# A three-layer relational graph network: source rows of the counting stage from a product of digit codes, and a reordered start

## The diff under test

The source row of an edge with low bits `s = 16 a + b` is one where `s` equals the column `s' = 16 a' + b'`. The change writes `1 - (a-a')^2 - (b-b')^2` as a product of four numbers of the edge, `a`, `b`, `a^2 + b^2` and 1, with four rows of a fixed pattern of the columns, `2a'`, `2b'`, -1 and `1 - a'^2 - b'^2`. It is one where the two agree and at most zero elsewhere, so a ReLU makes the row. TensorE makes this product for two groups at once (a batch) in two matmuls, one for each half of a group, each of 32 rows and 256 columns, where the pattern's zeros choose the two groups among eight; ScalarE makes all four rows of a batch with one ReLU over 125x512. VectorE makes the edge codes and the pattern ahead of the counts, and twelve DMAs put the codes four to a place across partitions.

Besides: x is loaded by ScalarE's queue beside the edges; ScalarE normalises all ten node tiles with a ReLU of scale and bias, in the place of VectorE and GpSimd; the maximum of the root matrix comes from one reduction over a whole load instead of seven; GpSimd makes the low half of the unturned features; the first root tile is computed whole before the counts, and the other six stand beside the counts in six rounds each after four leading rounds; the last of the five steps that zero `counts` comes after the input layout.

```diff
+BATCH = 2
+BATCHES = GROUPS // BATCH
+CODES = 4
+PLACES = P // CODES
+PLACED = (GP + PLACES - 1) // PLACES
+DIGIT = 16
+PATTERN_SUBS = LO_ROW // CODES
...
 ROUNDS = GROUPS // RING
-ROOT_ROUNDS = 5
-LEAD = ROUNDS - T[0] * ROOT_ROUNDS
+ROOT_ROUNDS = 6
+LEAD = ROUNDS - (T[0] - 1) * ROOT_ROUNDS
...
         ring_src = flat_ih[:, RING * SUBS * WIN_COLS:RING * SUBS * (WIN_COLS + P)].rearrange(
-            "p (s u c) -> p s u c", s=RING, u=SUBS)
+            "p (b u s c) -> p b u s c", b=RING // BATCH, u=SUBS, s=BATCH)
...
-        assert used + 10 <= RELS * N
-        src_squares = part[0:SUB, 0:RING * P // 2].bitcast(F16).rearrange("p (s c) -> p s c", s=RING)
+        used += 10
+        pattern = flat_i[:, used:used + PATTERN_SUBS * P // 2].bitcast(F16)
+        used += PATTERN_SUBS * P // 2
+        assert used <= RELS * N
+        HALF_SUBS = HALVES * SUBS * SUB
+        codes = [late[:, NODE_TILES * IN_CH + a * HALF_SUBS // 2:NODE_TILES * IN_CH + (a + 1) * HALF_SUBS // 2].bitcast(F16)
+                 for a in range(PLACED - 1)] + [spare[:, 0:HALF_SUBS]]
+        feats = flat_a[0:GP, 12 * HE:14 * HE].bitcast(F16).rearrange("p (f i) -> p f i", f=CODES)
+        digit_hi, digit_lo = rows_of(11).bitcast(I32), rows_of(14).bitcast(I32)
...
-        def root_bank(t, c):
-            return trio[:, 0, c] if t % 2 == 0 else (pair[:, 0], pair[:, 1], trio[:, 1, 2])[c]
         def emb_bank(o):
-            return (root_bank(o, 0) if o < T[0] else pair[:, o % 2])[0:EMB_COLS, 0:P]
+            return (trio[:, 1, 2] if o < T[0] else pair[:, o % 2])[0:EMB_COLS, 0:P]
+        def batch_rows(b):
+            half, p = b * BATCH // GP, b * BATCH % GP
+            quarter, place = p % PLACES // PATTERN_SUBS * LO_ROW, p % PATTERN_SUBS
+            place_codes = codes[p // PLACES][quarter:quarter + LO_ROW].rearrange("p (h u i) -> p h u i", h=HALVES, u=SUBS)[:, half]
+            return place_codes, pattern[quarter:quarter + LO_ROW, place * P:(place + BATCH) * P]
+        def batch_bank(b):
+            return pair[0:SUB, b % 2].rearrange("p (u c) -> p u c", u=SUBS)
...
@@ -396,32 +432,38 @@
             for a, arr in enumerate((dst, src, edge_type)):
                 sp.dma_start(ed[:, a], arr.rearrange("(h p i) -> p h i", h=HALVES, p=GP)
                              ).then_inc(edges_in, 16)
-            for r in [at + n for at in (0, LO_ROW) for n in range(TYPES)]:
-                sp.dma_start(type_i[r:r + 1, :], node_type.rearrange("(a n) -> a n", a=1)
-                             ).then_inc(small_in, 16)
             sp.dma_start(emb, node_emb).then_inc(small_in, 16)
             for l in range(LAYERS):
                 sp.dma_start(bias_rows[FIRST[l]:FIRST[l] + T[l], :],
                              bias[l].rearrange("(t p) -> t p", p=P)).then_inc(small_in, 16)
-            sp.dma_start(x_sb[:, 0:X_FIRST, :],
-                         x[0:X_FIRST * P, :].rearrange("(j p) c -> p j c", p=P)).then_inc(x_first_in, 16)
-            sp.dma_start(x_sb[:, X_FIRST:NODE_TILES - 1, :],
-                         x[X_FIRST * P:FULL_ROWS, :].rearrange("(j p) c -> p j c", p=P)).then_inc(x_in, 16)
-            sp.dma_start(x_sb[0:LAST_ROWS, NODE_TILES - 1, :], x[FULL_ROWS:N, :]).then_inc(x_in, 16)
+            for r in [at + n for at in (0, LO_ROW) for n in range(TYPES)]:
+                sp.dma_start(type_i[r:r + 1, :], node_type.rearrange("(a n) -> a n", a=1)
+                             ).then_inc(types_in, 16)
+            sp.wait_ge(x_first_in, 16)
+            sp.dma_start(root_rows.rearrange("p (k e) -> p k e", k=ROW_TILES),
+                         w_root1.rearrange("(k p) e -> p k e", p=P)).then_inc(root_rows_in, 16)
             sp.dma_start(type_n[:, 0:NODE_TILES - 1], node_type[0:FULL_ROWS].rearrange("(j p) -> p j", p=P),
-                         allow_slow_non_contiguous=True).then_inc(small_in, 16)
+                         allow_slow_non_contiguous=True).then_inc(nodes_in, 16)
             sp.dma_start(type_n[0:LAST_ROWS, NODE_TILES - 1:NODE_TILES],
-                         node_type[FULL_ROWS:N].rearrange("(p a) -> p a", a=1)).then_inc(small_in, 16)
+                         node_type[FULL_ROWS:N].rearrange("(p a) -> p a", a=1)).then_inc(nodes_in, 16)
+            sp.wait_ge(coded, 1)
+            for a in range(PLACED):
+                n = min(PLACES, GP - a * PLACES)
+                for f in range(CODES):
+                    sp.dma_start(codes[a][f:f + CODES * (n - 1) + 1:CODES, :], feats[a * PLACES:a * PLACES + n, f, :]
+                                 ).then_inc(codes_in, 16)
...
             def fill_rows(q, l, m, kt):
+                sp.wait_ge(raw_used, q - 1)
+                sp.dma_start(raw0[q % 2][:, 0:T[l] * P], mats[l][m][kt * P:(kt + 1) * P, :]).then_inc(raw_in[q % 2], 16)
+            def fill_block(q, m, t):
                 if q >= 2:
                     sp.wait_ge(raw_used, q - 1)
-                sp.dma_start(raw0[q % 2][:, 0:T[l] * P], mats[l][m][kt * P:(kt + 1) * P, :]).then_inc(raw_in[q % 2], 16)
-            def fill_block(q, m, t):
-                sp.wait_ge(raw_used, q - 1)
                 sp.dma_start(raw0[q % 2].rearrange("p (k e) -> p k e", k=ROW_TILES),
                              mats[0][m][:, t * P:(t + 1) * P].rearrange("(k p) e -> p k e", p=P)
                              ).then_inc(raw_in[q % 2], 16)
@@ -432,8 +474,6 @@
                     n = 2 * ROW_TILES * (turn - 1) + 2 * t + i
                     fill_rows(next_fill(turn, t, i), 1, n % MATS, n // MATS)
-            for kt in range(ROW_TILES):
-                fill_rows(scan_fill(0, kt), 0, RELS, kt)
             for t in range(T[0]):
                 fill_block(own_fill(0, t), RELS, t)
...
-            pool.wait_ge(stats_ready, 1)
-            for j in range(DVE_NORMS, NODE_TILES):
-                normalise(pool, j).then_inc(x_normed, 1)
-            for n in range(2, JOINS + 1):
+            join(2)
+            for j in range(NODE_TILES):
+                rows = P if j < NODE_TILES - 1 else LAST_ROWS
+                pool.wait_ge(h0n_hi, j + 1)
+                pool.tensor_tensor(h0n[0:rows, 1, j, :], x_sb[0:rows, j, :], h0n[0:rows, 0, j, :],
+                                   ALU.subtract).then_inc(h0n_lo, 1)
...
         @block.scalar
         def _(act):
+            act.dma_start(x_sb[:, 0:X_FIRST, :],
+                          x[0:X_FIRST * P, :].rearrange("(j p) c -> p j c", p=P)).then_inc(x_first_in, 16)
+            act.dma_start(x_sb[:, X_FIRST:NODE_TILES - 1, :],
+                          x[X_FIRST * P:FULL_ROWS, :].rearrange("(j p) c -> p j c", p=P)).then_inc(x_in, 16)
+            act.dma_start(x_sb[0:LAST_ROWS, NODE_TILES - 1, :], x[FULL_ROWS:N, :]).then_inc(x_in, 16)
             for a in range(4):
                 act.wait_ge(keys_turned, a + 1)
-                nc.scalar.activation(keys_t[:, a], trio[0:SUB, a % 2, a // 2, 0:SUBS * GROUPS].rearrange(
+                nc.scalar.activation(keys_far[:, a - 1] if a else keys_t, trio[0:SUB, a % 2, a // 2, 0:SUBS * GROUPS].rearrange(
                     "p (u g) -> p u g", u=SUBS), ACT.Copy).then_inc(keys_kept, 1)
...
-            for j in range(0, NODE_TILES, ZERO_TILES):
-                zero_counts(j)
-            act.wait_ge(var_ready, 1)
-            nc.scalar.activation(std, var_eps, ACT.Sqrt).then_inc(std_ready, 1)
-            def high_node(j):
-                rows = P if j < NODE_TILES - 1 else LAST_ROWS
-                nc.scalar.activation(h0n[0:rows, 0, j, :], x_sb[0:rows, j, :], ACT.Relu).then_inc(h0n_hi, 1)
-            act.wait_ge(x_normed, NODE_TILES)
-            for k in range(FULL):
-                high_node(k)
-                act.wait_ge(h0_ready, k + 1)
-                for c, (c0, cw) in enumerate(H0_CHUNKS):
-                    last = nc.scalar.activation(h_a[:, 0, k, c0:c0 + cw], trio[:, k % 2, c, 0:cw],
-                                                ACT.Relu)
-                last.then_inc(h0_hi, 1)
-            for j in range(FULL, NODE_TILES):
-                high_node(j)
...
-            def source_square(g, slot):
-                nc.scalar.activation(src_squares[:, slot, :], iota_h[0:SUB, 0:P], ACT.Square, scale=-1.0,
-                                     bias=keys_t[:, 1, 0, bass.ds(g, 1)]).then_inc(src_squared, 1)
-            def source_row(g, slot):
-                act.wait_ge(src_squared, g + 1)
-                act.wait_ge(group_counted, g + RING_CREDIT - RING + 1)
-                nc.scalar.activation(ring_src[0:SUB, slot, 0, :], src_squares[:, slot, :], ACT.Relu, scale=-1.0,
-                                     bias=one[0:SUB]).then_inc(src_hot, 1)
-            def evict_round(it, between=None, ahead=True):
+            for j in range(0, NODE_TILES - ZERO_TILES, ZERO_TILES):
+                zero_counts(j)
+            act.wait_ge(var_ready, 1)
+            nc.scalar.activation(std, var_eps, ACT.Sqrt).then_inc(std_ready, 1)
+            act.wait_ge(stats_ready, 1)
+            for j in range(NODE_TILES):
```

(299 more changed lines are left out.)

103 lines of the change are left out of this document (44 added, 59 removed).

## The computation

```python
h = maximum(layernorm(x), 0)                          # x: 1250 x 768, f32
h = concatenate([h, node_emb[node_type]], axis=-1)    # 1250 x 896
for w_rel, w_root, bias in the three layers:          # 896 -> 896 -> 768 -> 768
    xw  = einsum('nd,rde->rne', h, w_rel)             # 3 relations
    msg = xw[edge_type, src]                          # 40000 edges
    count = segment_sum(one_hot(edge_type, 3), dst, 1250)
    inv = where(count > 0, 1 / maximum(count, 1), 0)
    agg = segment_sum(msg * inv[dst, edge_type][:, None], dst, 1250)
    h = relu(agg + h @ w_root + bias)
out = x + h                                           # 1250 x 768, f32
```

## Where the time went without the edit

| | |
|---|---|
| time, median of 3 runs | 1600.87 us (1600.8 to 1604.04) |
| the profiled execution's own time | 1599.61 us |
| its span | 1597.9 us |
| granted TensorE clock, mean over the span | 0.974 |
| TensorE matmul (PE) busy | 1484.9 us, 93% |
| VectorE (DVE) busy | 791.1 us, 50% |
| ScalarE (ACT) busy | 415.8 us, 26% |
| GpSimd (POOL) busy | 15.8 us, 1% |

### Its profile

The page is one execution under the profiler, slowest core; times in us unless marked ns, Lnnn a source line. Parts: engine busy times, 40 slices in busy tenths (PEclk is TensorE's granted clock), DMA queues, the critical chain, the costliest instruction groups (busy, mean ns, idle before and its releaser), DMA issues.

```text
span 1597.9 us, 25103 instructions
## 1 busy us (share of the span) xinstructions
PE 1484.9 (93%) x8518; PEld 841.4 (53%) x8518; DVE 791.1 (50%) x1644; ACT 415.8 (26%) x854; POOL 15.8 (1%) x25
## 2 busy tenths in 40 slices
PE   1377878999999999999999999999999999999997
PEld 1223434555555555555555555555555555556564
DVE  6788887546636654863333433333434232333313
ACT  4479987111111012222021211111120201111110
POOL 0200000000000000000000000000000000000000
PEclk9759999999999999999999999999999999999998
DMA  4200000224123321202020202020201112020100
GB/s 132 73 20 24 14 23 13 71 72 120 60 73 104 107 71 35 81 21 83 3 86 17 68 20 66 20 66 20 82 1 56 37 35 65 7 71 16 29 16 16
DMA packets 97184, 79.64 MB, mean 50 GB/s; under 512 B 5062, under 2 KB 85588, under 8 KB 97120
## 3 DMA queue, kind: packets, MB, share of 16 engines
q1 hardware_dynamic: 89440, 74.99, 15.6%
q10 hardware_dynamic: 7680, 3.84, 0.9%
HBM read 74.79 MB, written 3.84 MB: 49 GB/s over the span
## 4 chain that ended last, share of the span: by engine, by line
PE 88%; DVE 5%; ACT 3%; issue 2%; DMA 1%; POOL 1%; DVEq 1%; SPq 0%; ACTq 0%
PE trio L1496 24%; PE pair L1470 24%; PE trio L1349 14%; PE trio L1411 12%; PE trio L1488 8%; PE trio L1313 2%; DVE inv L904 1%; PE pair L1349 1%; ACT counts L545 1%; PE trio L1401 1%; DVE counts L910 1%; PE trio L1355 1%; DMA h_b<-in_node_type_dram 1%; POOL late L388 1%; DVE h_a L887 1%
## 5 line engine op out<-in xcount | busy, mean ns | idle before, releaser
L1496 PE MATMUL trio<-counts,late 128*128 (+4 forms) x2160 | 382.5, 339 | 0.0
L1496 PEld LDWEIGHTS trio<-counts,late 128*128 (+2 forms) x2160 | 211.1, 98 | 169.0
L1349 PE MATMUL trio<-h_a,w_split 128*128 128x416 f16 (+1 forms) x1404 | 275.9, 343 | 8.4 <-DVE h_a L1007 8.4
L1014 DVE SCALAR_TENSOR_TENSOR late<-pair,sc,late 128x384 f16<-128x384 f32 x120 | 74.1, 618 | 292.0 <-ACT late L703 290.3
L1470 PE MATMUL pair<-w_split,h_b 128*128 128x384 f16 (+1 forms) x1260 | 205.7, 326 | 0.0
L1349 PEld LDWEIGHTS trio<-h_a,w_split 128*128 128x128 f16 x1404 | 136.5, 98 | 118.2 <-DVE h_a L1007 10.2
L1411 PE MATMUL trio<-counts,h_b 128*128 128x416 f16 (+3 forms) x1080 | 190.8, 339 | 0.0
L703 ACT ACTIVATE late<-pair,sc 128x384 f16<-128x384 f32 x120 | 69.6, 580 | 449.0 <-PE pair L1470 449.0
L1470 PE MATMUL pair<-w_split,h_a 128*128 128x384 f16 (+1 forms) x1080 | 176.5, 326 | 0.0
L1192 DVE SCALAR_TENSOR_TENSOR part<-trio,sc,inv 128x416 f32<-128x416 f32 (+1 forms) x108 | 70.4, 652 | 206.3 <-PE trio L1496 203.8
L1470 PEld LDWEIGHTS pair<-w_split,h_b 128*128 (+2 forms) x1260 | 126.6, 100 | 78.5
(11 more groups left out here) (161 smaller groups left out, 1101.3 us busy)
## 6 DMA issues: line engine op xcount, KB each, us to landing
w_split<-in_L_gnn_w_rel_dram SPq DMA_DIRECT2D x42, 448.0 KB, 4.0
late<-in_L_gnn_w_rel_dram SPq DMA_DIRECT2D x36, 256.0 KB, 3.3
w_split<-in_L_gnn_w_rel_dram SPq DMA_DIRECT2D x21, 384.0 KB, 3.1
late<-in_L_gnn_w_rel_dram SPq DMA_DIRECT2D x18, 384.0 KB, 3.3
w_split<-in_L_gnn_w_root_dram SPq DMA_DIRECT2D x14, 448.0 KB, 3.8
late<-in_L_gnn_w_rel_dram SPq DMA_DIRECT2D x18, 192.0 KB, 2.8
h_b<-in_x_dram SPq DMA_DIRECT2D x6, 576.0 KB
out_dram<-h_b ACTq DMA_DIRECT2D x6, 576.0 KB
```

The lines of the kernel that those rows point to most:

```text
L1014: V.scalar_tensor_tensor(out=lo, in0=pair[0:rows, bank, 0:RELS * P], scalar=c_(l, M_SCALE)[0:rows], in1=hi, op0=ALU.mult, op1=ALU.subtract ...
L1349: M.matmul(bank(c)[:, 0:cw], split0[o % 2][:, k, pw, :], h_a[:, ph, k, c0:c0 + cw], start=(n == 0), stop=False)
L1496: last = M.matmul(trio[:, slot, c, 0:cw], msgs[pm][0:rows, bass.ds(j, 1), r * P:(r + 1) * P].rearrange("p j e -> p (j e)"), counts[0:rows, ...
```

## A guess before measuring

ScalarE was taken to bound the 160 counting groups, with TensorE and VectorE near the limit afterwards. 37 us gained there less 2 us lost ahead gave 1600.9 - 35 = 1566 us, range 1547 to 1586 us.

## On the chip

New time over old: 0.9875, so faster.

The changed kernel takes 1581.78 us, median of 4 runs (1580.79 to 1583.10), against 1600.84 us before: ratio 0.9875, 95% interval 0.9861 to 0.9890, so 19 us faster. The profiled run took 1580.79 us, its span is 1579.1 us.

A forecast was written before the change was run, and what follows sets the result against it.

The forecast's parts named there:

- the reason given for the gain: Counting groups: new source rows relieve ScalarE and VectorE, stage takes 153 us instead of 190, 37 us gained.
- That ScalarE was the limit, and ceases to be it: Counting groups: ScalarE limits at 43.75 us busy in 48; afterwards TensorE and VectorE are near the limit together.
- what the products cost TensorE: Blocks of 24 groups: two 256-column matmuls per two groups add about 0.11 us a group, TensorE needing about 20.5 us.
- the 16 groups ahead of the blocks: Counting stage: 15 us for the 16 leading groups, beside six blocks of 23 us, 138 us.
- The waits: Each block of 24 groups: waits bring TensorE's about 20.5 us to 23 us.
- The start: Ahead of the counts: work leaving VectorE and GpSimd against codes, shuffles, scan and first root product; even, 2 us lost.
- The first root tile: Ahead of the counts: the first root product comes in at a granted clock of 0.50.
- The way to the other side: Codes and scan delay input layout 20 us, GpSimd's subtractions cost VectorE's counts 37 us: about 1610 us; chance of slower 0.04.

The follow-up runs named there:

- the narrow products: Changed kernel, but from the third batch on one source-product matmul of 16 columns replaces two of 256, ReLU and waits kept; 1573.82 us, ratio 0.9813.

## Afterwards

### Why the kernel is 19 us faster, and not 35

The forecast was 1566 us, faster by 35; measured are 1581.8 us, faster by 19. The direction and the range held, the size did not, and the reason given for the gain was wrong: it was to come from the new source rows, and it came from the reordering. That the time lies inside the range is in part luck, since the forecast never priced the reordered counts with the old rows.

**What made the gain.** The cause is the reordering, not the source rows. The changed kernel with the old source rows put back took 1579.4 us, 2.4 us less than the changed kernel (1581.8). It has x loaded beside the edges, normalised on ScalarE, one scan of the root matrix instead of seven, and the first root tile ahead of the counts, where TensorE had little to do. In its profile the stage of the counts begins at 75.2 us, with one root tile done, where the kernel before had none at 80.1 us; the counts and six tiles then take 175.4 us, where counts and seven took 190.5 us. That is 4.9 and 15.1 us, the 20.0 us by which its span is shorter. How much each part of the reordering gives is open: no run separates them.

**That ScalarE was the limit, and ceases to be it, was right.** The forecast read ScalarE as the fullest engine among the counts and expected TensorE and VectorE to come next. The new function of ScalarE was put at 0.3 us a group and takes 600 ns for two. From 100 to 240 us ScalarE is busy for 135.3 us with the old rows and for 98.3 us with the products (the matmuls of digit codes with the pattern). Of the chain of waits in that stretch 78% lie on TensorE in the changed kernel, and 44% with the old rows.

**The step that failed: what the products cost TensorE.** The forecast gave a block (24 groups beside one root tile) 20.5 us of TensorE's own time and 2.5 us of waits, 23 us in all. Over the six blocks it takes 26.15 us on average. Six times 3.15 us are the whole shortfall of the stage, which took 171.7 us for a forecast of 153; the 16 groups ahead of the blocks took 14.8 us for a forecast of 15.

- The products were mis-sized. They were put at 0.11 us a group by the rate of 416-column matmuls. The chain shows 0.36 us for a pair, which serves two groups, and 0.10 us on the pass or count behind it, 0.23 us a group. With that a block costs TensorE 24 x 0.31 for the counts + 18 x 0.54 for the root tile's passes + 0.55 for the types + 0.3 for the embeddings + 12 x 0.46 for the products, an estimate of 23.5 us at full clock. The products have 2.9 of the 3.15 us. With one product of 16 columns in place of each pair, 0.21 us per two groups less, the kernel took 1573.8 us, 8 us less than the changed kernel. The Trainium skill, "TensorE: Matmul & The Clock Gate", section "Back-to-back issue gap", gives N / 2.4 + 2.5 ns for a matmul of N columns in isolation at the higher clock, an estimate of 0.22 us for the pair and so the forecast's size; the trace shows 0.36 us, and the measurement decides.
- The waits were sized about right: 26.15 us are 2.65 over the 23.5, for a forecast of 2.5. Most of them lie at the hand-over, where a root tile is finished and ScalarE takes it out of PSUM before the next one starts: about 5 us pass from the last matmul of a tile to the first pass of the next, ScalarE is busy for nearly all of it, TensorE for two thirds, and the first passes behind run at half clock. With takes of 16 columns at five hand-overs the kernel took 1574.6 us, 7.2 us less; four blocks took 24.2 us each, and the granted clock from 100 to 240 us was 0.98 instead of 0.95. The products also took one of the two sets of PSUM banks between which root tiles had alternated; that this costs anything is not shown, since the gap was 5.5 us with two sets as well.

**Why the products as such bring nothing.** They move work from ScalarE and VectorE to TensorE, and the blocks take almost as long as with the old rows: 26.15 us on average with products, 26.5 us without. In the whole stage they win 3.7 us (171.7 for 175.4) and lose 4.8 us ahead of it, where the digit codes and the pattern lie on the chain of VectorE (transposes begin at 51.9 instead of 46.7 us). They pay only where TensorE has room: with a third of the root passes left out of both kernels, the one with products took 1570.2 us and the one with the old rows 1575.0 us. The old rows gained 4.4 us from that too: ScalarE, at its limit there, waited less for counts, and its idle time in the stage fell from 6.9 to 2.6 us.

**The start** was forecast at 2 us lost, its parts taken as even without a price; the stage of the counts begins 0.1 us earlier. The parts are 4.9 us won by the reordering and 4.8 us lost to codes and pattern. The first root tile was put at half clock, by the granted clock of 0.50 that the kernel before had at that time. It ran from 67.9 to 80.0 us in a stretch (60 to 80 us) with a granted clock of 0.91, in which TensorE was busy for 15.2 of 20 us; in the kernel before it was busy for 7.0 us of the same stretch.

**The way to the other side**, VectorE delayed by codes and scan and slowed by GpSimd until about 1610 us, did not come: the input layout ended 12 us earlier, VectorE has 106.8 us of work in the 140 us from 100 to 240 us, and GpSimd's ten subtractions are over before the counts begin.

### What to carry to other kernels

Before work is moved off the fullest engine, price it on the engine that receives it, in that stage, by its spacing in the chain with the matmul behind it included. Where that engine is at 84% already, the limit changes its name and the time stays. Price also what the rest of a change does without its main idea: here that was the whole gain. And look at the places where an engine that is full on average gives way to another: at the hand-overs ScalarE set the pace though it was busy for only 70% of the stage.

### What the runs showed of the hardware

- A product of 32 rows among matmuls of 125 and 128 rows costs more than its columns: its weight load of 32x125 takes a median of 131 ns (98 ns for 128x128), and the pass or count behind it is 0.10 us late, even behind a product of 16 columns. The Trainium skill, "TensorEngine Tiling (Array Packing)", section "Key Properties", says that changing the tiling mode drains TensorE. The trace is in line with that, with the 0.10 us and with the weight load's idle 0.30 us ahead of the product and 0.17 us behind it, but it doesn't name the mode.
  The timeline of the changed kernel, weight loads of a product and of the pass behind it:

```profile
187.56 0.18 PEld L1411 LDWEIGHTS pair<-inv,late 32*125 32x125 f16 x2 [0.30 <-issue]
...
187.92 0.29 PEld L1447 LDWEIGHTS trio<-h_a,w_split 128*128 128x128 f16 x3 [0.17 <-issue]
```

- 16 columns take 0.15 us there, 256 columns 0.18.
- Less work on TensorE went with a lower clock in most runs: with the narrow products the granted clock from 100 to 240 us was 0.90 and with two of three passes 0.91, against 0.95. Over the whole span it is 0.982 to 0.987 in seven of eight runs of these two kernels, against 0.986 to 0.989 in the changed kernel; the eighth has 0.992. Runs of the kernel with narrow products at 0.992 and at 0.983 to 0.985 lie 8 to 11 us apart. In the kernel before, where ScalarE is the fullest engine of this stage, runs at a mean clock of 0.990 took 1600.2 and 1601.4 us, inside the 1599.6 to 1603.6 us of those at 0.972 to 0.974.
- Behind a hand-over in which TensorE was busy for 3.59 of 5.15 us, the granted clock was 0.50 from 151.5 to 153.5 us; with takes of 16 columns TensorE was busy for 3.26 of 3.88 us at the same place, and the clock stayed at 1.00.
